# Reordering the first loads and the first products of a fused two-layer attention kernel

### What does this kernel compute?

```python
def layer0(cond, x, weight_matrix, W_proj, b_proj):
    u = gelu(cond @ W_proj + b_proj)
    W_u, W_e = weight_matrix[:256], weight_matrix[256:]
    return (u @ W_u)[:, None, :] + einsum('bnd,dc->bnc', x, W_e)

def layer1(cond, x, Wq1, bq1, Wq2, bq2, Wk1, bk1, Wk2, bk2, Wv, bv, alpha):
    X1e = broadcast(cond[:, None, :])
    Q1, K1 = X1e @ Wq1 + bq1, X1e @ Wk1 + bk1
    Q2, K2 = x @ Wq2 + bq2, x @ Wk2 + bk2
    V = concatenate([X1e, x], -1) @ Wv + bv
    A = softmax(Q2 @ K2.T / 16) - alpha * softmax(Q1 @ K1.T / 16)
    return A @ V

x = x + layer0(cond, x, ...)
x = x + layer1(cond, x, ...)
```

### What does the change do?

The loads are issued in another order: x of batch 0 and We first, then Wp, Wq1 and Wu. TensorE runs 15 fillers in one stretch (before: 10, then u, then 3), and then x W of batch 0, u, q1, r, H, h0 and the queries of batch 0; the order before was u, x W, r, H, q1, the queries of batch 0, h0. The fillers' tile holds ones instead of zeros. The low part of x of batch 0 is made on VectorE, between two steps of the split of W, instead of on GpSimd. The columns of the condition's softmax, `p1_columns`, are made behind the exponent bias of batch 0 instead of ahead of its maximum.

```diff
--- before.py
+++ after.py
@@ -164,7 +164,7 @@
 
         block = ctx.enter_context(nc.Block())
 
-        IDLE_FIRST, IDLE_SECOND = 10, 3
+        IDLE = 15
 
         @block.sync
         def _(sp):
@@ -174,13 +174,13 @@
                     sp.wait_ge(xs_done, j - NX + 1)
                 sp.dma_start(x_col[:, j % NX], x_columns[j]).then_inc(x_loaded[j % NX], 16)
 
-            sp.dma_start(wp_in[:], wp_rows).then_inc(ld["wp"], 16)
             load(0)
             sp.dma_start(we_in[:], we_rows).then_inc(ld["we"], 16)
+            sp.dma_start(wp_in[:], wp_rows).then_inc(ld["wp"], 16)
+            sp.dma_start(wq1_in[:], wq1_rows).then_inc(ld["wq1"], 16)
             sp.dma_start(wu_in[:], wu_rows).then_inc(ld["wu"], 16)
             sp.dma_start(wk2T_in[:], wk2_columns).then_inc(ld["wk2"], 16)
             sp.dma_start(wq2T_in[:], wq2_columns).then_inc(ld["wq2"], 16)
-            sp.dma_start(wq1_in[:], wq1_rows).then_inc(ld["wq1"], 16)
             load(1)
             sp.dma_start(wk1_in[:], wk1_rows).then_inc(ld["wk1"], 16)
             sp.dma_start(wv2_in[:], wv2_rows).then_inc(ld["wv2"], 16)
@@ -247,17 +247,17 @@
                                         a_h[:, i % 2].bitcast(F32).rearrange("p k (s b j) -> p (k s) b j", s=ST, b=QB),
                                         ALU.subtract).then_inc(al_done, 1)
 
-            for j in range(B):
+            nc.gpsimd.memset(wv_h[:, :, D:VN].bitcast(F32), 0.0)
+            nc.gpsimd.memset(wv_l[:, :, D:VN].bitcast(F32), 0.0).then_inc(pad_made, 1)
+            for j in range(1, B):
                 pool.wait_ge(x_loaded[j % NX], 16 * (j // NX + 1))
-                if j >= 2:
+                if j == 1:
+                    pool.wait_ge(xs_done, 1)
+                else:
                     pool.wait_ge(x1_done, j - 1)
-                if j >= 1:
-                    nc.gpsimd.tensor_tensor(x_h[:, j % 2], x_col[:, j % NX], zeros[:], ALU.add).then_inc(xh_done, 1)
+                nc.gpsimd.tensor_tensor(x_h[:, j % 2], x_col[:, j % NX], zeros[:], ALU.add).then_inc(xh_done, 1)
                 pool.wait_ge(xh_done, j + 1)
                 nc.gpsimd.tensor_tensor(x_l[:, j % 2], x_col[:, j % NX], x_h[:, j % 2].bitcast(F32), ALU.subtract).then_inc(xs_done, 1)
-                if j == 0:
-                    nc.gpsimd.memset(wv_h[:, :, D:VN].bitcast(F32), 0.0)
-                    nc.gpsimd.memset(wv_l[:, :, D:VN].bitcast(F32), 0.0).then_inc(pad_made, 1)
                 if j >= 4:
                     a_low(j - 4)
             for i in range(B - 4, BY_DMA):
@@ -383,14 +383,15 @@
                 last.then_inc(av_done, 1)
 
             pe.wait_ge(idle_made, 1)
-            idle(IDLE_FIRST)
+            idle(IDLE)
+            pe.wait_ge(prep_sb["wh"], 1)
+            pe.wait_ge(prep_sb["wh_diagonal"], 1)
+            rows_of_x1(0)
             pe.wait_ge(ld["cond"], 16)
             pe.wait_ge(ld["wp"], 16)
             vector_product(u_ps, wp_in, condT).then_inc(prep_pe["u"], 1)
-            idle(IDLE_SECOND)
-            pe.wait_ge(prep_sb["wh"], 1)
-            pe.wait_ge(prep_sb["wh_diagonal"], 1)
-            rows_of_x1(0)
+            pe.wait_ge(ld["wq1"], 16)
+            vector_product(q1_ps, wq1_in, condT)
             pe.wait_ge(prep_sb["u"], 1)
             pe.wait_ge(ld["wu"], 16)
             vector_product(r_ps, wu_in, uT).then_inc(prep_pe["r"], 1)
@@ -400,13 +401,10 @@
                 for c in range(DT):
                     last = mm(v_ps[:, t, 0:D + 1], wq2T_in[:, c, t * P:(t + 1) * P], wk2T_in[:, c, :], start=(c == 0), stop=(c == DT - 1))
                 last.then_inc(prep_pe["h"], 1)
-            pe.wait_ge(prep_sb["r"], 1)
-            pe.wait_ge(ld["wq1"], 16)
-            vector_product(q1_ps, wq1_in, condT)
+            pe.wait_ge(ld["bias"], 16)
+            vector_product(h0_ps, wk2T_in, biasT[:, :, BROW["bq2"]:BROW["bq2"] + 1]).then_inc(prep_pe["h0"], 1)
             pe.wait_ge(prep_sb["hh"], DT)
             queries(0)
-            pe.wait_ge(ld["bias"], 16)
-            vector_product(h0_ps, wk2T_in, biasT[:, :, BROW["bq2"]:BROW["bq2"] + 1]).then_inc(prep_pe["h0"], 1)
             pe.wait_ge(ld["wk1"], 16)
             vector_product(k1_ps, wk1_in, condT).then_inc(prep_pe["heads"], 1)
             rows_of_x1(1)
@@ -615,13 +613,15 @@
                     dve.wait_ge(o_stored[i % NO], 16 * (i // NO))
                 tt(o_sb[:, i % NO], o_ps[:, i % NP], rowT[:, :, i:i + 1].to_broadcast([P, DT, S]), ALU.add).then_inc(o_done, 1)
 
-            nc.vector.memset(idle_in[:].bitcast(F32), 0.0).then_inc(idle_made, 1)
+            nc.vector.memset(idle_in[:].bitcast(F32), 1.0).then_inc(idle_made, 1)
             dve.wait_ge(ident_made, 1)
             dve.wait_ge(ld["we"], 16)
             diagonal = [(slice(None), t, slice(t * P, (t + 1) * P)) for t in range(DT)]
             for at in diagonal:
                 last = tt(w_h[at], we_in[at], ident[:], ALU.add)
             last.then_inc(prep_sb["wh_diagonal"], 1)
+            dve.wait_ge(xh_done, 1)
+            tt(x_l[:, 0], x_col[:, 0], x_h[:, 0].bitcast(F32), ALU.subtract).then_inc(xs_done, 1)
             for at in diagonal:
                 last = tt(we_in[at], we_in[at], ident[:], ALU.add)
             last.then_inc(prep_sb["w"], 1)
@@ -700,13 +700,14 @@
             x1_low(1)
             uniform_softmax()
             v_low(0)
-            p1_columns()
             dve.wait_ge(prep_sb["c0"], 1)
             for i in range(B - 2):
                 if i >= 1:
                     x1_low(i + 1)
                 maximum(i)
                 exponent_bias(i)
+                if i == 0:
+                    p1_columns()
                 if i == 1:
                     c_of_cond()
                     rows()
```

### What does the profiler show before the change?

How to read it: one execution, slowest core, us unless ns; L and a number is a source line. 1 busy time by engine, 2 the same in 40 slices (tenths; PEclk the granted TensorE clock), 3 DMA queues, 4 the chain that set the end, 5 groups by cost and what they waited for, 6 DMA issues and landing times.

```text
span 249.4 us, 5495 instructions
## 1 busy us (share of the span) xinstructions
PE 244.0 (98%) x2001; PEld 241.9 (97%) x2001; DVE 163.3 (65%) x384; ACT 156.0 (63%) x400; POOL 120.7 (48%) x103
## 2 busy tenths in 40 slices
PE   8999999999999999999999999999999999999994
PEld 7898999999999999999999999999999999999994
DVE  2456877666766776666667766666777666667664
ACT  4434566677666666776666667756666776666673
POOL 3452455554466654444666544456665444562220
PEclk9999999999999999999999999999999999999999
DMA  6900234555353534554452545545354455333303
GB/s 216 368 14 0 94 118 149 151 168 169 134 162 102 165 134 155 171 170 129 133 178 98 164 155 160 168 129 161 107 168 146 151 158 171 126 126 115 99 30 141
DMA packets 32714, 35.26 MB, mean 141 GB/s; under 512 B 4016, under 2 KB 19632, under 8 KB 32688
## 3 DMA queue, kind: packets, MB, share of 16 engines
q1 hardware_dynamic: 32256, 34.75, 43.3%
q10 hardware_dynamic: 432, 0.17, 0.3%
HBM read 18.65 MB, written 16.25 MB: 140 GB/s over the span
## 4 chain that ended last, share of the span: by engine, by line
PE 96%; DVE 1%; DMA 1%; issue 0%; DVEq 0%
PE o_ps L279 37%; PE v_ps L279 19%; PE s_ps L279 18%; PE t_ps L279 18%; PE o_ps L273 1%; DMA condT<-in_cond_columns 1%; PE s_ps L273 1%; PE v_ps L401 1%; PE v_ps L362 0%; PE v_ps L357 0%; DVE neg_max L597 0%; DVE v_l L585 0%; DVE o_sb L745 0%; PE t_ps L347 0%; DVEq L31 0%
## 5 line engine op out<-in xcount | busy, mean ns | idle before, releaser
L246 POOL TENSOR_TENSOR a_l<-a_keys,a_h 128x512 fp32r<-128x512 f32 x30 | 39.0, 1300 | 102.1 <-ACT a_h L491 98.9
L496 ACT ACTIVATE e_nat<-s_ps,exp_bias 128x256 f32<-128x256 f32 x64 | 29.8, 471 | 67.6 <-DVE exp_bias L606 67.6
L255 POOL TENSOR_TENSOR x_h<-x_col,zeros 128x512 fp32r<-128x512 f32 x31 | 40.2, 1298 | 11.8 <-PE o_ps L279 8.7
L592 DVE STREAM_TRANSPOSE a_blocks<-a_cut 128x512 f32<-128x512 f32 x30 | 21.3, 711 | 34.9 <-ACT a_cut L506 34.9
L257 POOL TENSOR_TENSOR x_l<-x_col,x_h 128x512 fp32r<-128x512 f32 x32 | 41.3, 1291 | 5.5 <-ACT x_h L463 3.0
L572 DVE SCALAR_TENSOR_TENSOR x_l<-o_ps,rT,x_h 128x256 fp32r<-128x256 f32 x64 | 28.0, 479 | 14.4 <-ACT x_h L476 14.4
L506 ACT ACTIVATE a_cut<-e_nat,neg_alpha_p,r_den 128x256 f32<-128x256 f32 x60 | 32.8, 594 | 7.1 <-DVE r_den L610 7.1
L476 ACT ACTIVATE x_h<-o_ps,rT 128x256 fp32r<-128x256 f32 x64 | 26.9, 473 | 7.1 <-DVE rT L635 2.9
L579 DVE SCALAR_TENSOR_TENSOR t_l<-t_ps,h0T,t_h 128x256 fp32r<-128x256 f32 x64 | 28.0, 479 | 1.2 <-ACT t_h L482 0.9
L482 ACT ACTIVATE t_h<-t_ps,h0T 128x256 fp32r<-128x256 f32 x64 | 26.1, 458 | 2.3 <-DVE h0T L645 2.3
L279 PE MATMUL v_ps<-wv_h,x_h 128*128 128x258 f32 x128 | 26.0, 284 | 0.6 <-DVE exp_bias L606 0.6
(11 more groups left out here) (103 smaller groups left out, 521.7 us busy)
## 6 DMA issues: line engine op xcount, KB each, us to landing
x_col<-in_x_columns SPq DMA_DIRECT2D x32, 256.0 KB, 3.1
out<-o_sb SPq DMA_DIRECT2D x31, 256.0 KB, 3.2
a_dram<-a_blocks SPq DMA_DIRECT2D x30, 256.0 KB, 2.0
a_keys<-a_dram SPq DMA_DIRECT2D x120, 64.0 KB, 2.0
wv_in<-in_wv_rows SPq DMA_DIRECT2D x2, 256.0 KB, 5.9
wk2T_in<-in_wk_columns SPq DMA_DIRECT2D x1, 257.0 KB, 5.0
wp_in<-in_wp_rows SPq DMA_DIRECT2D x1, 256.0 KB, 2.8
we_in<-in_we_rows SPq DMA_DIRECT2D x1, 256.0 KB, 3.5
```

The source lines that it names most:

```text
L246: nc.gpsimd.tensor_tensor(a_l[:, i % 2].rearrange("p k (s b j) -> p (k s) b j", s=ST, b=QB), keys_of(i), a_h[:, i % 2].bitcast(F32).rearra ...
L255: nc.gpsimd.tensor_tensor(x_h[:, j % 2], x_col[:, j % NX], zeros[:], ALU.add).then_inc(xh_done, 1)
L496: last = activation(e_nat[:, s, :], s_ps[:, s, :], ACT.Exp, bias=exp_bias[:, s:s + 1], accum_out=den[:, s:s + 1])
```

### What were the times without the change?

| | |
|---|---|
| time, median of 3 runs | 252.19 us (251.75 to 252.28) |
| the profiled execution's own time | 251.28 us |
| its span, first to last instruction | 249.4 us |
| TensorE busy (PE) | 244.0 us, 98% of the span |
| VectorE (DVE) / ScalarE (ACT) / GpSimd (POOL) busy | 163.3 / 156.0 / 120.7 us |
| chain of work that ended last | PE 96%, DVE 1%, DMA 1% |
| granted TensorE clock | 1.000 mean; every one of the 40 slices of the span shows the top level |

### Did it help?

The kernel now needs 1.0% less time.

The changed kernel takes 249.91 us (median of 6 executions, 249.50 to 250.23), the kernel before 252.16 us beside it (median of 6, 251.75 to 254.28). The ratio is 0.990, 95% interval 0.9865 to 0.9936: 1% faster, clear of the noise, and by 0.2 us more than the forecast range allowed.

The account below looks back on a forecast made before the run. The prediction took TensorE, busy 98% of the span, as the bound; 0.97 (q1) + 0.57 (exponent bias wait), about 1.5 us, less 0.2 held back, gave 252.19 - 1.3 = 250.9 us, range 250.1 to 251.9.

Parts of the forecast that it names:

- TensorE's chain sets the end: Whole span: TensorE, busy 98%, hardly pauses from about 26 us on, so a microsecond saved in the ramp reaches the end unchanged.
- Up to r, the row that the condition adds to x, nothing is won by the order alone: Ramp: We lands about 0.8 us earlier, yet r ends near 10.3 us, as before, so reordering alone gains nothing there.
- q1 is free between u and r: Ramp on TensorE: q1's 0.97 us between H and the first queries is gone.
- The wait for the first exponent bias goes: First maximum: TensorE's 0.57 us wait for the exponent bias should go, with the softmax columns made behind that bias.
- the sum: Whole kernel: 0.97 + 0.57, about 1.5 us, lowered to 1.3 and subtracted from 252.19 us, giving 250.9.
- held 0.2 us back: Ramp: 0.2 us taken off the gain in case part of x W still runs at the slow pace.
- The named way to a slower kernel: Small products behind x W: TensorE falls back to slow pace, H and queries cost about 2 us more, near 252.8; slower 0.07.

### Why the time fell by more than forecast: the step that failed

**The main cause of the outcome is two things in the ramp, one foreseen, one not.** The foreseen one is 1.5 us less work and waiting in TensorE's chain. The other is that the kernel before seldom ran its ramp as well as in the one recorded execution, while the changed kernel nearly always does. The spans of the kernel before lay a few tenths of a microsecond above the recorded 249.4 in about half of its executions, the early ones, and some 2.5 to 3.5 us above it in the others, the long ones, in which TensorE's clock rises late. The spans of the changed kernel lay from 247.6 to 247.9 in 17 of 18.

**TensorE's chain sets the end: right.** The products of batch 1 moved from 15.98 to 14.92 us, the second values from 22.97 to 21.44, the end of the span from 249.4 to 247.9. What the ramp saved reached the end.

**Up to r, the row that the condition adds to x, nothing is won by the order alone: right.** r ended at 10.13 us instead of 10.30; the forecast was 10.3. We landed at about 4.4 and W's low part was ready at 6.60, forecast 6.8.

**q1 is free between u and r: right in its place, 0.97 us forecast, 0.77 measured.** With q1 put back behind H the kernel took 250.53 us against 249.76. The forecast named the order of the products but not the reason: r needs u's gelu, and without q1 TensorE waits 0.56 us for it. A short product that needs nothing new fills that wait.

**The wait for the first exponent bias goes: right, 0.57 us.** With the softmax columns put back ahead of the first maximum the wait of 0.57 us was there again. In the trace it moved the second values by 0.47 us, while the median time rose from 249.9 (249.8 in a later set) to 250.04 only, so by 0.1 to 0.3. In that trace an earlier rise of the clock gave 0.26 us back ahead of it; for the other executions the difference stays open.

**The failed step: the sum was taken off the median, with the ramp as one recorded execution showed it.** The forecast subtracted 1.3 us from 252.19, the median, but its durations came from an execution of 251.28 us, 0.9 less, in which TensorE's clock rose at 9.02 us. What the ramp of the median execution loses beyond that one was a term of the sum, and it was put at nothing. Yet of 64 further executions of the kernel before whose spans are on record none was shorter than 249.5 us, against 249.4 there; 31 lay from 249.5 to 250.3 and 33 from 251.9 to 254.5. In a recorded one of the long group, with the clock's rise at 16.04 us, r took 1.75 us and H 3.77, where the execution of 251.28 us had 0.97 and 1.98. The forecast did consider the slow pace, but on the wrong side: it held 0.2 us back in case part of x W still ran slowly. Part of it did (1.19 and 1.05 us for groups of four products, then 0.72), and r still ended no later than forecast.

In the first six executions of the kernel before only one was long, so the 2.25 us between the medians set early executions against early ones. Beside each other on one chip the early groups have medians of 251.61 and 249.74 us, 1.87 us apart, 0.4 us more than the 1.5 us between the two recorded spans. That the pace can cost as much is shown by the kernel before with more fillers: with the clock's rise at 10.23 us instead of 9.02, H started 0.51 us later, though x W started within 0.06 us of the same moment. But of the early executions of the kernel before itself only one has a trace, and the landing of We varies as well (5.23 us there, 6.64 in the long one), so how much of the 0.4 us is pace isn't shown. Where the other 0.4 of the 2.25 us lies, in the first set of executions alone, stays open.

**What sets the pace.** In all traces the ramp starts at half pace, the 1.2 GHz level. The rise to 2.4 GHz comes at 4.31 to 7.16 us, at the end of the fillers or within x W, in the four traces with 15 fillers in one stretch; at 9.02 and 10.23 us, at the end of x W or within r, in two with the order of the kernel before; and at 16.04 and 16.49 us, only behind H, in the two long ones. Of twelve executions of the kernel before six were long; with 12 and 6 fillers instead of 10 and 3, which closed the pauses ahead of the first x W, none of twelve showed a late rise. With 10 fillers instead of 15 in the changed kernel, so with a pause of 1.35 us ahead of x W, eight of thirteen were long, and in a recorded one it was 8.5 us from the start of u to that of h0, the product behind H, instead of 4.4. So it is the fillers that reach up to x W that make the early rise nearly sure. The Trainium skill says in "TensorE: Matmul & The Clock Gate", section "Part 1: The HAM clock gate (the "warmup" mystery)", that "the default state is throttled, and activity releases the throttle", and that the moment of release varies by about 500 ns from run to run. The runs here agree that it varies, but by far more, and here the measurement decides: the same kernel rose at 9.02 us in one execution and at 16.04 us in another.

**The named way to a slower kernel: the clock does fall back, but rarely, and where is not shown.** The forecast's rival was that TensorE falls back to half pace within the small products behind x W, at a cost of about 2 us; H and the queries take 1.98 and 1.52 us at the fast pace, so a fall that lasted through both would cost some 3.5 (an estimate from these two). One of 18 executions of the changed kernel took 252.59 us with a mean granted clock of 0.991. With q1 put back, which leaves a wait of 0.56 us between the small products, four of twelve took about 252.2 us with 0.992 or 0.993, against 0.998 and more in the other eight; with more fillers in the kernel before one of twelve took 253.58 us with 0.986. A mean of 0.993 over a span of 250.3 us comes to 3.5 us at half pace and 1.75 us lost (an estimate from these two figures), about as much as these spans are longer than the 248.3 to 248.7 of the other eight. None of these was recorded instruction by instruction, so where the clock fell isn't shown, nor that the wait of 0.56 us is the reason.

**Not tried alone:** the new order of the loads, the move of x's low part to VectorE, and ones instead of zeros in the fillers. In the traces VectorE could start on We between 4.26 and 4.53 us in five executions with the new order of loads, and between 5.09 and 6.64 us in three with the old one.

### What carries over to other kernels?

Before a saving read from one trace is taken off a median, compare that execution's own time and span with the median's: here they were 0.9 us apart, and the ramp's loss beyond the recorded execution was the missing term. Look for one group of products whose duration differs twofold between ramp and steady state, and ask in how many executions the step comes where the trace has it; several spans of the unchanged kernel answer that. Keep TensorE at work on fillers without a pause until its real work begins, and put products that need nothing new into the waits of a chain of small ones.

### What did the runs show of the hardware that was not expected?

- The time of an unchanged kernel had two separate groups 2.35 us apart (medians of 251.75 and 254.10 us in one set of twelve). In the one traced execution of the long group TensorE's clock rose at 16.04 us, in the one of the early group at 9.02. In the changed kernel a pause of 1.35 us ahead of the first real product put eight of thirteen executions into a long group.
- TensorE can work for long at the lower level: with ten fillers it ran x W, u, q1, r and H from 5.04 us to 16.28 without a gap and all of it at half pace; the clock's full level is on record from 16.49 us on.
- The granted clock of the profile's stretches read 1.00 from the first microsecond on, while the same products took 1.75 us there and 0.97 later: the trace has no record of the clock ahead of its rise. In the ramp the pace has to be read from durations.
- The same pair of VectorE additions took 1.52 us beside a GpSimd subtraction that had begun 0.11 us earlier, and 0.49 us in another execution of the same kernel, in which they began 0.09 us behind the subtraction's end.
